# Two attentions rewritten: tiled score and context products, three-term fp32r projections, and one copy for a unit's flipped probabilities

## The chip, the cores and the metric

The kernel runs on one core of one Trainium2 chip. The metric is device microseconds of one execution. TensorE (PE) multiplies; VectorE (DVE), ScalarE (ACT) and GpSimd (POOL) work on elements; SyncE (SP) issues most DMA transfers. Each engine takes its own instructions in order, and they wait for each other through semaphores.

## The reference, cut to what matters

A tensor of 4 images, 512 channels and 16x16 pixels goes through an image attention, a row convolution, an attention and a mixture of experts (layer 2), and an attention with a feed-forward block and a mixture of experts (layer 3). The change concerns the two attentions in the middle. Each image is a sequence of 256 tokens of 512 numbers, and there are 16 heads of 32:

```python
t = t + _L2_attn_ref(_ln_t(t), ...)       # qkv = h @ Wqkv.T + b; softmax(q k' / sqrt(32)) v; @ out_w.T + out_b
t = t + _L2_ffn_ref(_ln_t(t), ...)
t = t + _L3_attn_ref(_ln_t(t), ...)       # layernorm (scale, shift), causal attention, Wo + bo, then gelu feed-forward
t = t + _L3_ffn_ref(_ln_t(t), ...)
```

## The kernel before

Tokens lie on 128 partitions: an image is two token tiles `t` of 128. An attention loops over the four images `b`, and in each over eight units `n`: unit `n` is a token tile (`n // 4`) and a group of four heads (`n % 4`). Everything is float32. On TensorE a unit is:

- `scores`: per head one product of 128 queries by 256 keys. The queries lie in `qz`, in which VectorE's `queries_out` has written each group four times, masked by head (`headmask`), so that the contraction over all 128 partitions picks one head. The causal layer adds a bf16 mask product per head, and its first token tile has 128 keys only.
- `flips`: eight transposes of 128x128 that turn the probabilities `PR` around, into PSUM banks 4 and 5.
- `mixes`: per head and key tile one product with the flipped probabilities as the loaded operand and 32 columns of `V` as the streamed one, into bank 6.

VectorE finds the maxima (`tops`), copies the flipped probabilities bank by bank (`flipped`), and divides a token tile's context by its sums (`context`). ScalarE takes the exponentials (`exps`), which also give the sums. When a token tile is done, TensorE flips its context (`context_flip`), ScalarE copies it (`context_out`), and TensorE multiplies it by the output weights (`project`); VectorE adds it to the rows (`residual`).

Between the units of one image and of the next stand the next image's `maps` (queries and keys, from the normed and flipped rows `xnt`) and `values`; they have PSUM banks of the scores and of the flips, so no unit runs beside them. Rows of the next image are normed (`stats`, GpSimd's `roots`, `norm`) and flipped (`rows_flip`) during the units. The loop over images is a hardware loop for three images, and the last image is written out behind it. In layer 3, VectorE first adds the experts' results to the rows (`combine`), which are loaded from `ytok` by `load_back`; the rows `OB` and `VB` follow on the same queue, and GpSimd's `attention` waits for them before its first `roots`.

The dense layers and the experts of this kernel already multiply in fp32r: each operand is split into a rounded part (ScalarE's copy) and the rest (VectorE's difference), and three of the four partial products are summed (`parted`).

Of the kernel before, what the change touches and what calls it, by code (L numbers as in the profile page):

```python
# [25 lines left out]
F32 = mybir.dt.float32  # L26
F32R = mybir.dt.float32r
# [7 lines left out]
P = 128  # L35
# [78 lines left out]
def build(nc, a):  # L114
    ctx = ExitStack()
    with ctx:
# [8 lines left out]
        WC = sb("WC", [P, 8192])  # L125
        R = sb("R", [P, NT, D])
        H = sb("H", [P, NT * D])
        SC = sb("SC", [P, 5120])
# [16 lines left out]
        wk = sb("wk", [P, NT, K3])  # L145
        mx = sb("mx", [P, 32])
# [35 lines left out]
        xnt = chunks(XT[:, 0:KC * PIX])  # L182
        kT = chunks(XT[:, 1024:1024 + KC * PIX])
        V = chunks(XT[:, 2048:2048 + 2 * D], 2)
        qz = WAB[:, 8192:12288].rearrange("p (g h n) -> p g h n", g=NG, h=HPG)
        PR = SC[:, 0:2048].rearrange("p (u h n) -> p u h n", u=2, h=HPG)
        PT = SC[:, 2048:3072].rearrange("p (s h j n) -> p s h j n", s=2, h=2, j=2)
        ctxn = SC[:, 3072:3584]
        ctxT = chunks(SC[:, 3584:4096])
# [3 lines left out]
        wo_2 = chunks(WAB[:, 6144:8192])  # L193
        w_3 = [chunks(WC[:, 2048 * n:2048 * n + 2048]) for n in range(4)]
# [69 lines left out]
        def sems(prefix, names):  # L264
# [3 lines left out]
        att = sems("att", "var rstd xn tp xnt qk qe ke v ve s nm e t pt ctx cn ct cte y d res")  # L268
# [11 lines left out]
            2: dict(causal=False, q=lambda k, g: wqkv_2[:, k, P * g:P * g + P], k=lambda k, g: wqkv_2[:, k, D + P * g:D + P * g + P],  # L280
                    v=lambda k: wqkv_2[:, k, 2 * D:3 * D], o=lambda k: wo_2[:, k, :], qb="qb2", kb="kb2"),
            3: dict(causal=True, q=lambda k, g: w_3[0][:, k, P * g:P * g + P], k=lambda k, g: w_3[1][:, k, P * g:P * g + P],
                    v=lambda k: w_3[2][:, k, :], o=lambda k: w_3[3][:, k, :], qb="zero", kb="zero"),
# [17 lines left out]
        AT = {2: 0, 3: 1}  # L301
        NORM = {2: 0, 25: 1, 3: 2}
# [11 lines left out]

# [20 lines left out]
        def _(sp):  # L336
# [13 lines left out]
            sp.dma_start(base_gu, a["base_gu"].rearrange("(k p) n -> p k n", p=P)).then_inc(ld_base, 16)  # L350
# [32 lines left out]
            def load_back(l):  # L383
# [6 lines left out]
                for t in range(NT):  # L390

                    b = t // 2 if l == 3 else min(t // 2, 1)
                    sp.dma_start(yk[l][:, t], src[t * P:t * P + P, :, :]).then_inc(cmb[f"y{b}"], 16)
# [5 lines left out]

            store_rows(2)  # L400
            slots_in(2)

            sp.wait_ge(tok_a, NT // 2)
            sp.wait_ge(tok_d, NT // 2)
# [9 lines left out]
            sp.wait_ge(att["res"], HEAD + NT)  # L414
# [158 lines left out]
        def _(pe):  # L573
# [78 lines left out]
            def attention(l):  # L652
# [6 lines left out]
                def rows_flip(b, t, first=False):  # L659
# [4 lines left out]
                    elif not first:  # L664
                        pe.wait_ge(s["res"], HEAD + 2 * (b - 1))
# [1078 lines left out]
```

## Time and profile before

| what | us |
|---|---|
| three runs: median (lowest to highest) | 2076.84 (2076.18 to 2079.25) |
| profiled execution: span from first to last instruction | 2075.0 |
| TensorE matmul busy | 1890.8 (91%) |
| TensorE weight load busy | 1560.6 (75%) |
| VectorE busy | 1000.1 (48%) |
| ScalarE busy | 676.9 (33%) |
| GpSimd busy | 326.2 (16%) |

The profiled execution's own time is its span and what lies around it; the median of the runs stands 1.8 us above the span. The unmasked attention lies between 190 and 471.5 us of the span, the causal one between 1009.4 and 1314.4. A matmul's duration in a row counts its way through the array too, so instructions that follow each other overlap in the rows, and the price of one is the distance between two starts. PEclk is the granted TensorE clock as a share of 2.4 GHz.

### The profile page before, as it was taken

Reading aid. Unit: us, or ns where it says so; the run is one execution under the profiler, and the core shown is the slowest. Engines: PE = TensorE matmul, PEld = TensorE weight load, DVE = VectorE, ACT = ScalarE, POOL = GpSimd, SP = SyncE. Lnnn points to the kernel's source line nnn. Section 1 sums busy time; section 2 is a strip of 40 time slices with the busy share of each in tenths; the row PEclk is TensorE's granted clock in tenths of the full one; section 3 lists DMA queues with packets and bytes.
Section 4 is the critical chain, followed back from the end, with each engine's and each line's share of the span. In section 5 each row is a group of like instructions: output and inputs, shape, how many; then the busy total and the mean of one; then the engine's idle time right before and its main releaser. Section 6 shows DMA issues by size and latency. Waiting matters only on the chain.

```text
span 2075.0 us, 32399 instructions
## 1 busy us (share of the span) xinstructions
PE 1890.8 (91%) x9724; PEld 1560.6 (75%) x9725; DVE 1000.1 (48%) x1641; ACT 676.9 (33%) x1437; POOL 326.2 (16%) x410
## 2 busy tenths in 40 slices
PE   8998999998998999999489999499989998999992
PEld 3897787876886888888367777388868777898971
DVE  2233554555455444555244555534355554545665
ACT  1210322233323323343122332344433233334441
POOL 0000000000040222222110110400000061434430
PEclk9999999999999999999779999699999999999995
DMA  7000000001023443535710001000050004545566
GB/s 306 0 0 0 1 0 0 0 1 41 1 92 142 153 152 106 192 147 187 261 48 1 0 0 41 1 1 0 1 208 1 0 1 124 188 145 174 198 210 228
DMA packets 75302, 173.89 MB, mean 84 GB/s; under 512 B 16192, under 2 KB 22496, under 8 KB 69600
## 3 DMA queue, kind: packets, MB, share of 16 engines
q1 hardware_dynamic: 63968, 141.45, 19.1%
q0 software_dynamic: 11264, 31.53, 4.5%
q8 instruction: 41, 0.67, 0.1%
q14 instruction: 29, 0.24, 0.0%
HBM read 150.87 MB, written 22.08 MB: 83 GB/s over the span
## 4 chain that ended last, share of the span: by engine, by line
PE 80%; DVE 10%; DMA 3%; issue 3%; ACT 2%; POOL 1%; DVEq 1%; SPq 1%; ACTq 0%; POOLq 0%
PE PS L577 31%; PE PS L878 16%; PE PS L898 9%; PE PS L840 8%; PE PS L581 5%; PE PS L635 5%; PE PS L690 4%; DVE R L1277 2%; DMA WC<-in_e_gu 1%; DVE SC L1408 1%; PE PS L589 1%; DVE SC L1340 1%; DVE XL L1415 1%; DVE WE L1603 1%; DVE stat L1260 1%
## 5 line engine op out<-in xcount | busy, mean ns | idle before, releaser
L878 PE MATMUL PS<-WE,XE 128*128 128x512 f32 (+1 forms) x1944 | 401.2, 364 | 8.7 <-DVE WE L1603 7.3
L878 PEld LDWEIGHTS PS<-WE,XE 128*128 128x128 f32 x1944 | 343.3, 191 | 51.0 <-issue 9.5
L577 PE MATMUL PS<-XH,GU 128*128 128x512 f32 x864 | 280.9, 394 | 12.8 <-DVE XL L1415 9.6
L581 PE MATMUL PS<-CST,SC 128*128 128x128 f32 (+1 forms) x1213 | 181.9, 287 | 81.9 <-DVE SC L1306 33.8
L581 PEld LDWEIGHTS PS<-CST,SC 128*128 128x128 f32 (+1 forms) x1213 | 150.8, 151 | 114.1 <-issue 52.6
L898 PE MATMUL PS<-WE,XE 128*128 128x512 f32 (+1 forms) x855 | 213.7, 401 | 13.3 <-DVE WE L1603 7.5
L1603 DVE TENSOR_TENSOR WE<-WC,WE 128x704 fp32r<-128x704 f32 (+2 forms) x144 | 191.6, 1371 | 65.7 <-ACT WE L1113 43.3
L840 PE MATMUL PS<-DN,HID 128*128 128x512 f32 x840 | 202.3, 390 | 3.4 <-DVE HID L1587 3.2
L577 PEld LDWEIGHTS PS<-XH,GU 128*128 128x128 f32 x864 | 164.3, 190 | 49.0 <-DVE XL L1415 9.9
L898 PEld LDWEIGHTS PS<-WE,XE 128*128 128x128 f32 (+1 forms) x855 | 157.4, 190 | 46.8 <-DVE WE L1603 8.2
L840 PEld LDWEIGHTS PS<-DN,HID 128*128 128x128 f32 x840 | 157.3, 188 | 37.5 <-DVE HID L1587 5.0
L577 PE MATMUL PS<-XL,GU 128*128 128x512 f32 x432 | 169.8, 393 | 0.0
L1005 ACT ACTIVATE SC<-PS,nm 128x256 f32<-128x256 f32 (+1 forms) x256 | 111.0, 452 | 145.2 <-DVE nm L1332 140.7
L577 PEld LDWEIGHTS PS<-XT,SC 128*128 128x128 f32 x896 | 109.5, 196 | 25.2 <-DVE SC L1340 22.4
L690 PE MATMUL PS<-XT,WAB 128*128 128x256 f32 (+1 forms) x512 | 126.6, 384 | 0.0
L577 PE MATMUL PS<-XT,SC 128*128 128x32 f32 x896 | 111.5, 278 | 15.8 <-DVE SC L1340 15.7
L1113 ACT ACTIVATE WE<-WC 128x704 fp32r<-128x704 f32 (+1 forms) x96 | 106.8, 1161 | 42.9 <-PE PS L878 25.8
L1624 DVE TENSOR_TENSOR SC<-PS,SC 128x512 f32<-128x512 f32 (+1 forms) x81 | 47.4, 607 | 150.0 <-ACT SC L1129 148.6
L1129 ACT ACTIVATE SC<-PS 128x512 f32<-128x512 f32 (+1 forms) x81 | 40.8, 531 | 223.7 <-PE PS L878 222.3
L635 PE MATMUL PS<-XT,WC 128*128 x960 | 111.2, 276 | 2.1 <-DVE XT L1244 0.4
L635 PEld LDWEIGHTS PS<-XT,WC 128*128 128x128 f32 x960 | 109.6, 192 | 3.9 <-issue 3.6
L690 PEld LDWEIGHTS PS<-XT,WAB 128*128 128x128 f32 x512 | 91.6, 204 | 17.5 <-issue 6.6
(201 smaller groups left out, 2269.8 us busy)
## 6 DMA issues: line engine op xcount, KB each, us to landing
WC<-in_e_gu SPq DMA_DIRECT2D x16, 2048.0 KB, 8.7
WC<-in_e_gu SPq DMA_DIRECT2D x32, 704.0 KB, 4.3
WC<-in_e_d SPq DMA_DIRECT2D x16, 1024.0 KB, 7.2
WC<-in_e_d SPq DMA_DIRECT2D x16, 512.0 KB, 4.1
WAB<-ytok SPq DMA_DIRECT2D x8, 1024.0 KB, 12.2
WAB<-in_s_w SPq DMA_DIRECT2D x1, 5632.0 KB, 16.6
WAB<-in_base_gu SPq DMA_DIRECT2D x1, 4096.0 KB, 23.0
xrows<-SC SPq DMA_DIRECT2D x16, 256.0 KB, 2.6
```

Of the source, the lines that this page charges most:

```text
L577: last = nc.tensor.matmul(out, lhsT, rhs, start=n == 0, stop=n == len(pairs) - 1)
L581: return nc.tensor.transpose(out, src, ident if ident_ is None else ident_)
L635: mm = nc.tensor.matmul(PS[:, o, 0:B * WW], wc_1[:, k, P * o:P * o + P], XT5[:, k, :, bass.ds(h, 1), :], start=k == 0, stop=k == KC - 1, s ...
L690: last = nc.tensor.matmul(out, qz[:, g, h, P * t:P * t + P], kT[:, g, 0:w], start=True, stop=not causal_)
L840: last = nc.tensor.matmul(PS[:, 4 + i, :], lhsT, rhs, start=f == 0 and n == 0, stop=f == nf - 1 and n == 2)
L878: last = nc.tensor.matmul(PS[:, 2 * blk + part, 0:bw], lhsT, rhs, start=k == 0 and m == 0, stop=k == KC - 1 and m == 2)
L898: last = nc.tensor.matmul(PS[:, 7, :], lhsT, rhs, start=m == 0 and p == 0, stop=m == 1 and p == len(pairs) - 1)
L1005: last = nc.scalar.activation(PR[:, n % 2, h, 0:w], two_banks(n)[:, h, 0:w], ACT.Exp, bias=nm[:, c:c + 1], scale=SCALE, accum_out=sums[:, ...
L1113: nc.scalar.activation(e_gu[l][0][:, 2 * h + k, :], e_in[l][h][:, k, :], ACT.Copy).then_inc(s[f"hi{h}"], 1)
L1277: ins = v.scalar_tensor_tensor(at, yk[l][:, bass.ds(n, 1), j, :].rearrange("p o n -> p (o n)"), wk[:, bass.ds(n, 1), j], at, ALU.mult, ALU ...
L1603: v.tensor_tensor(dst, full, high.bitcast(F32), ALU.subtract).then_inc(s[name], 1)
L1624: v.tensor_tensor(h_e[:, blk, 0:bw], PS[:, 2 * blk + 1, 0:bw], sg_e[:, blk, 0:bw], ALU.mult).then_inc(s["hh"], 1)
```

## The change

The two attentions are written anew; the rest of the kernel changes only where buffers and loads meet them.

- **Projections** (`maps`, `values`, `project`) are fp32r products of three terms, as in the dense layers: 12 instructions instead of 8 for a contraction of 512. The weights are split ahead of the attention: ScalarE copies 8 pieces of 128x1024, and GpSimd (layer 2) or VectorE (layer 3) takes the differences. The flipped rows are split by ScalarE's `columns` and VectorE's `columns_low`; in layer 3 the scaled rows go through a buffer `cols3` first. The context is split by `context_high` and `context_low`.
- **Scores** contract over the 32 partitions of one head: no masked copies (`qz` goes, `qT` is the plain queries). A unit is now two heads from each of two groups, in the order of `head`, and neighbouring products lie in different 32-row groups of the array and in different banks. In layer 3 two mask products of 256 columns come first.
- **Context** (`mixes`): `V` is the loaded operand (128x32) and the flipped probabilities (128 columns) are streamed; the result is the transposed context at partitions 32q of bank 6 (`tile_position`), so `context_flip` and `context_out` go.
- **Division by the sums** moves ahead of the flips: VectorE's `weights` scales the four 128x256 blocks of a unit in place.
- **Flipped probabilities** are copied by ScalarE, one instruction over both banks.
- **Order**: the next image's `maps` and `values` are cut into jobs of one bank (bank 7), one job per unit, between `scores` and `mixes`; `kT`, `qT` and `V` are doubled. Rows are normed two images ahead. All loops over images are written out.
- **Loads**: `base_gu` and `fw1` come in four pieces, the last one after the last projection (the split weights lie in their place); `OB` and `VB` for layer 3 are loaded after layer 2's attention; ScalarE waits for the last product of layer 2's experts before it splits layer 3's weights.

The diff, cut to its core:

```diff
+        def head(n, slot):
+            pair, rows = n % NG // 2, n % 2
+            return 2 * pair + slot % 2, 2 * rows + slot // 2
...
+            sp.wait_ge(att["v"], HEAD + 2 * B)
+            for k in range(KC - 1):
+                sp.dma_start(base_gu[:, k, :], up[k]).then_inc(ld_base, 16)
+            sp.wait_ge(att["y"], HEAD + 2 * B)
+            sp.dma_start(base_gu[:, KC - 1, :], up[KC - 1]).then_inc(ld_base, 16)
             store_rows(2)
+            sp.wait_ge(att["res"], HEAD + NT)
+            sp.dma_start(OB[:, :], a["fb2"].partition_broadcast(P)).then_inc(ld_rows3, 16)
+            sp.dma_start(VB[:, :], a["bo3"].partition_broadcast(P)).then_inc(ld_rows3, 16)
...
+            for i in range(8):
+                pool.wait_ge(att["wh"], HEAD + i + 1)
+                nc.gpsimd.tensor_tensor(att_low[2][i], att_raw[2][i], att_high[i].bitcast(F32), ALU.subtract).then_inc(att["wl"], 1)
             attention(2)
...
+                def maps(b, w, pair, bank):
+                    for h in range(2):
+                        g = 2 * pair + h
+                        last = product(PS[:, bank, PIX * h:PIX * h + PIX], [one for k in range(KC) for one in parted(
+                            (w(0, k, g), xnt[0][:, k, :]), (w(1, k, g), xnt[1][:, k, :]))])
+                    last.then_inc(s["qk"], 1)
...
+                    if u >= 2:
+                        pe.wait_ge(s["e"], HEAD + u - 1)
+                    if causal_:
+                        for r in range(2):
+                            nc.tensor.matmul(two_banks(n)[:, 2 * r:2 * r + 2, P * t:P * t + P], identb[:, :],
+                                             causalb[:, :].unsqueeze(1).to_broadcast([P, 2, P]), start=True, stop=False, skip_group_check=True)
+                    for h in range(2):
+                        for r in range(2):
+                            g, q = head(n, 2 * r + h)
+                            rows = slice(HD * q, HD * q + HD)
+                            last = nc.tensor.matmul(two_banks(n)[:, 2 * r + h, 0:w], qT[b % 2][rows, g, P * t:P * t + P],
+                                                    kT[b % 2][rows, g, 0:w], start=not causal_, stop=True, skip_group_check=causal_)
...
+                    pe.wait_ge(s["pt"], HEAD + u + 1)
                     for f in range(2):
+                        for j in range(keys(causal_, t)):
+                            for hh in range(2):
+                                group, q = head(n, 2 * hh + f)
+                                c = HD * (HPG * group + q)
+                                last = nc.tensor.matmul(PS[HD * q:HD * q + HD, 6, P * group:P * group + P], V[b % 2][:, j, c:c + HD],
+                                                        PT[:, f, hh, j, :], start=j == 0, stop=j == keys(causal_, t) - 1,
+                                                        tile_position=(0, HD * q))
...
+                for u in range(UNITS * b0, end):
+                    b, n = u // UNITS, u % UNITS
+                    flips(u)
+                    if u + 2 < end:
+                        scores(u + 2)
+                    job(b, n)
+                    mixes(u)
+                    job_after(b, n)
...
+                def flipped(u):
+                    w = keys(causal_, u % UNITS // NG)
+                    act.wait_ge(s["t"], HEAD + u + 1)
+                    src = PS[:, 4:6, :].rearrange("p f (h j n) -> p (f h) j n", h=2, j=2)
+                    nc.scalar.activation(PT.rearrange("p f h j n -> p (f h) j n")[:, :, 0:w, :], src[:, :, 0:w, :], ACT.Copy).then_inc(s["pt"], 1)
...
+                    flipped(u)
+                    if nxt and n in (0, 1):
+                        columns(b + 1, n, 7)
+                    if u + 2 < end:
+                        exps(u + 2)
+                    if nxt and n in (4, 5):
+                        keys_out(b + 1, n - 4, 7)
...
+                def weights(u):
+                    n = u % UNITS
+                    w = P * keys(causal_, n // NG)
+                    dve.wait_ge(s["e"], HEAD + u + 1)
+                    own(v.reciprocal(slots_of(rinv, n), slots_of(sums, n)))
+                    for h in range(HPG):
+                        g, q = head(n, h)
+                        c = HEADS * (n // NG) + HPG * g + q
+                        ins = v.tensor_scalar(PR[:, n % 2, h, 0:w], PR[:, n % 2, h, 0:w], rinv[:, c:c + 1], None, ALU.mult)
+                    ins.then_inc(s["pn"], 1)
...
+                    if u + 1 < end:
+                        weights(u + 1)
+                    if n == 0 and b > b0:
+                        context_low(b - 1, 1)
+                    if n == NG:
+                        context_low(b, 0)
+                    if u + 2 < end:
+                        tops(u + 2)
+                    rest(b, n)
```

`job(b, n)` is the next image's `rows_flip` for n = 0 and 1, a half of the queries' `maps` for 2 and 3, of the keys' for 4 and 5, and `values` of one token tile for 6 and 7. `job_after` is `project` of the second token tile of the image before for n = 0 and of this image's first one for n = 5. `rest(b, n)` is VectorE's part of them.

## Rows read from the trace of the kernel before

**Rows 1.** Windows: each engine's busy time between two projections; PEclk: granted clock.

```profile
290.50:319.50 29.00, 29.00 (x199) 25.81 (x197) 20.00 (x33) 14.88 (x59) 4.13 (x6) 1.00 0.00 0
...
1136.00:1164.70 28.70, 25.60 (x172) 20.96 (x170) 20.01 (x38) 14.73 (x65) 7.50 (x16) 0.94 0.00 0
```

**Rows 2.** Timeline, unmasked attention: start, duration, engine, instruction [idle before <-releaser].

```profile
197.40 16.90 PE L577 MATMUL PS<-XT,WAB 128*128 128x256 f32 x64 [0.69 <-ACT XT L982]
...
226.63 1.63 PE L581 MATMUL PS<-CST,SC 128*128 128x128 f32 x8 [2.01 <-ACT SC L1005]
...
260.58 1.86 PEld L577 LDWEIGHTS PS<-XT,SC 128*128 128x128 f32 x16 [0.59 <-DVE SC L1340]
260.58 1.97 PE L577 MATMUL PS<-XT,SC 128*128 128x32 f32 x16 [0.35 <-DVE SC L1340]
...
262.39 1.07 PE L581 MATMUL PS<-CST,SC 128*128 128x128 f32 x8
...
273.04 7.07 PE L577 MATMUL PS<-XT,WAB 128*128 128x256 f32 x32
279.95 7.03 PE L577 MATMUL PS<-WAB,XT 128*128 128x512 f32 x16
...
424.38 1.04 PE L581 MATMUL PS<-CST,SC 128*128 128x128 f32 x8
...
470.81 0.69 DVE L1355 TENSOR_TENSOR R<-PS,R 128x512 f32<-128x512 f32 x1 [6.83 <-PE PS L577]
```

**Rows 3.** Timeline, causal attention: first map, first flips, last image.

```profile
1042.35 15.98 PE L577 MATMUL PS<-XT,WC 128*128 128x256 f32 x64 [1.60 <-ACT XT L985]
...
1070.52 1.11 PE L581 MATMUL PS<-CST,SC 128*128 128x128 f32 x4 [2.71 <-ACT SC L1005]
...
1269.39 0.60 PE L581 MATMUL PS<-CST,SC 128*128 128x128 f32 x4
...
1313.74 0.69 DVE L1355 TENSOR_TENSOR H<-PS,H 128x512 f32<-128x512 f32 x1 [6.83 <-PE PS L577]
```

**Rows 4.** Chain of waits, fp32r products: start, duration, what.

```profile
502.91 5.44 PE PS L577 x24
...
1807.54 3.87 PE PS L878 x24
```

**Rows 5.** Groups by line and shape: xcount | busy us, mean ns | idle.

```profile
L581 PE MATMUL PS<-CST,SC 128*128 128x128 f32 x1158 | 176.3, 289 | 80.5 <-DVE SC L1306 33.8 <-DVE SC L1408 20.3 <-DVE XL L1415 8.6
...
L1331 DVE TENSOR_REDUCE mx<-PS 128x4 f32<-128x1024 f32 x48 | 58.7, 1223 | 31.8 <-PE PS L690 20.9 <-PE PS L692 10.8
...
L1076 ACT ACTIVATE GU<-WAB 128x1024 fp32r<-128x1024 f32 x38 | 39.7, 1045 | 0.0
...
L1340 DVE COPY SC<-PS 128x256 f32<-128x256 f32 x32 | 12.1, 418 | 3.6 <-PE PS L581 2.9 <-DVE mv L1296 0.7
...
L1332 DVE TENSOR_SCALAR nm<-mx 128x4 f32<-128x4 f32 x64 | 11.6, 181 | 7.8 <-DVE mx L1331 2.5
...
L1306 DVE TENSOR_SCALAR SC<-R,mv,rstd 128x512 f32 x12 | 6.5, 543 | 0.7 <-DVE mv L1296 0.7
...
L1345 DVE RECIPROCAL rinv<-sums 128x16 f32<-128x16 f32 x16 | 3.9, 244 | 0.0
```

**Rows 6.** Timeline, ScalarE: first and last instruction of one unit's exponentials.

```profile
255.84 0.47 ACT L1005 ACTIVATE SC<-PS,nm 128x256 f32<-128x256 f32 x1 [2.36 <-DVE nm L1332]
...
257.56 0.21 ACT L1005 ACTIVATION_READ_ACCUMULATOR SC<-PS,nm 128x1 f32 x1
```

**Rows 7.** Timeline, start of the causal attention.

```profile
1019.88 1.54 DVE L1277 SCALAR_TENSOR_TENSOR R<-WAB,wk,R 128x512 f32<-128x512 f32 x2 [9.79 <-DMA WAB<-ytok]
...
1024.82 0.18 DVE L1296 BATCH_NORM_AGGREGATE mv<-stat 128x2 f32<-128x6 f32 x1
1030.99 0.23 POOL L464 TENSOR_SCALAR rstd<-mv 128x1 f32<-128x1 f32 x1 [19.08 <-DMA VB<-in_bo]
...
1034.30 0.55 DVE L1304 TENSOR_SCALAR H<-R,mv,rstd 128x512 f32<-128x512 f32 x1 [9.29 <-POOL rstd L473]
```

More of the change, by code:

```diff
@@ L666, in rows_flip @@
                     for k in range(KC):
-                        last = flip(PS[:, 7, P * k:P * k + P], xn[:, t, P * k:P * k + P])
+                        last = flip(PS[:, bank, P * k:P * k + P], xn[:, t, P * k:P * k + P])
                     last.then_inc(s["tp"], 1)
-                def maps(b, w, bank):
-                    for g in range(NG):
-                        product(PS[:, bank + g // 2, PIX * (g % 2):PIX * (g % 2) + PIX],
-                                [(w(k, g), xnt[:, k, :]) for k in range(KC)]).then_inc(s["qk"], 1)
@@ L676, in values @@
-                def values(b):
-                    for t in range(2):
-                        product(PS[:, 4 + t, :], [(xnt[:, k, P * t:P * t + P], A["v"](k)) for k in range(KC)]).then_inc(s["v"], 1)
-                def scores(b, n):
-                    t, g = n // NG, n % NG
+                def maps(b, w, pair, bank):
[4 more added lines that the diff above has]
+                    last.then_inc(s["qk"], 1)
@@ L682, in scores, with values @@
+                def values(b, t, bank):
+                    tok = slice(P * t, P * t + P)
+                    product(PS[:, bank, :], [one for k in range(KC) for one in parted(
+                        (xnt[0][:, k, tok], A["v"](0, k)), (xnt[1][:, k, tok], A["v"](1, k)))]).then_inc(s["v"], 1)
+                def scores(u):
+                    b, n = u // UNITS, u % UNITS
+                    t = n // NG
                     if n == 0:
-                        pe.wait_ge(s["qe"], HEAD + NG * b + NG)
@@ new lines, in attention @@
+                rows_flip(b0, 0, 7)
+                rows_flip(b0, 1, 6)
+                pe.wait_ge(s["xl"], HEAD + 2 * b0 + 2)
+                weights_in(2)
+                maps(b0, A["q"], 0, 4)
+                maps(b0, A["q"], 1, 5)
+                weights_in(4)
+                maps(b0, A["k"], 0, 7)
+                maps(b0, A["k"], 1, 6)
+                weights_in(6)
+                pe.wait_ge(s["qe"], HEAD + 2 * b0 + 1)
+                values(b0, 0, 4)
+                scores(UNITS * b0)
@@ L967, in _ @@
                                          bias=small("lb", k)).then_inc(row_fb, 1)
+            act.wait_ge(ld_a2, 64)
+            for i in range(8):
+                nc.scalar.activation(att_high[i], att_raw[2][i], ACT.Copy).then_inc(att["wh"], 1)
             for i in range(0, NT, 2):
@@ new lines, in attention @@
+                if l == 3:
+                    weights_low(0, 4)
+                for t in range(2):
+                    stats(b0, t)
+                norm(b0, 0)
+                norm(b0, 1)
+                columns_low(b0, 0, 7)
+                columns_low(b0, 1, 6)
+                if l == 3:
+                    weights_low(4, 8)
+                queries_out(b0, 0, 4)
+                queries_out(b0, 1, 5)
+                for t in range(2):
+                    stats(b0 + 1, t)
+                for t in range(2):
+                    norm(b0 + 1, t)
```

462 lines of the change are left out of this document (230 added, 232 removed).

## The prediction

> **What bounds the kernel now.** I read the windows view first, on one stretch between two projections of each attention, to see which engine has no room [rows 1]. In the unmasked attention TensorE is busy for all 29.0 us of such a stretch at full granted clock, VectorE for 20.0 and ScalarE for 14.9; in the causal one TensorE has 25.6 of 28.7. So the price of an image is the sum of its TensorE instructions. I then read the timeline of TensorE for what one instruction costs back to back [rows 2]. A float32 product is two instructions. A context product streams only 32 columns, yet 16 of them take from 260.58 to 262.39, 0.113 us each, as a 128x128 flip does (eight in 1.07, one alone 0.29 [rows 5], so (1.07 - 0.29)/7 = 0.11): they cost their weight load. A 256-column one costs 0.216 (32 from 273.04 to 279.95), a 512-column one about 0.43 (16 in 7.03). So 128 columns stream in 0.108 and cost 0.11 either way.
>
> One image of the unmasked attention before, in TensorE instructions: maps 64 x 0.216 = 13.8, values 16 x 0.43 = 6.9, projections 6.9, scores 64 x 0.216 = 13.8, flips of probabilities 64 x 0.113 = 7.2, flips of rows and of the context 16 x 0.113 = 1.8, context products 128 x 0.113 = 14.5. Sum 64.9 us. The trace has 424.38 - 226.63 = 197.8 for three images, 65.9 each [rows 2]: the sum explains the period. The causal layer needs (1269.39 - 1070.52)/3 = 66.3 [rows 3].
>
> **The change, part by part.**
>
> *Projections in fp32r, three terms.* 24 such 512-column instructions take 5.44 us in the dense layer, 0.227 each, and 24 of 352 columns take 3.87, 0.161 [rows 4]. The line through the two gives 0.121 at 256 columns; it can't be below the 0.113 of a weight load, so this is nearly a row. Per image: maps 96 x 0.121 = 11.6, values and projections 24 x 0.227 = 5.4 each.
>
> *Flips.* Those of the context go (the context is born transposed); row flips 8 x 0.113 = 0.9, probabilities 7.2. Plain work together: 11.6 + 5.4 + 5.4 + 0.9 + 7.2 = 30.5 us.
>
> *Tiled products.* Scores now contract over 32 rows, context products make 32 columns from a stream of 128. In sequence they are no cheaper: 64 x 0.216 = 13.8 and 128 x 0.11 = 14.1, together 27.9, against 13.8 + 14.5 before. 
>
> *Changes of shape.* Each unit goes from whole array (flips) to row tiles (scores) to whole array (the next image's job) to column tiles (context) and back: 4 x 8 = 32 per image. The rows never change shape, so again bounds: 0, or the 0.18 us by which an instruction outlasts its turn (0.29 for a flip that comes every 0.11), or that and an exposed weight load (16 loads take 1.86 us behind one another [rows 2], 0.12 a load, and at most 0.2 for one alone), 0.36. I take 0.20, near the middle: 6.4 us. The Trainium skill, "TensorEngine Tiling (Array Packing)", section Key Properties, says that a change of tiling mode drains TensorE, which speaks against this change; at the 0.18 by which an instruction outlasts its turn that rule makes 5.8 an image.
>
> An unmasked image is then 30.5 + 16.7 + 6.4 = 53.6 us of TensorE. The causal one: flips 48 x 0.113 = 5.4, so 28.7 plain, masks 16 x 0.12 = 1.9, scores 32 x 0.11 + 32 x 0.216 and context 96 x 0.11, 21.0 x 0.6 = 12.6, changes 6.4: 49.6. There ScalarE's columns grow (four scaled pieces, then a rounding copy, then VectorE's difference), and all hold bank 7, which the projection that follows needs; that holds TensorE about 2 us at the first unit and 1 or 2 later: 53.
>
> *The other engines.* ScalarE takes the flipped copy: one of 1024 columns; the nearest row is 1.045 us for that size from SBUF, so 1.03 to 1.2 [rows 5]. It is behind the scores and the job (over 1.2 us) except in a layer's last image, where about 0.2 would show. VectorE loses the two copies of a unit and the masked queries, and gains four scalings of 256 columns in place and a reciprocal (0.24). A 512-column scaling takes 0.54, a 256-column copy from PSUM 0.42, so each is between 0.27 and 0.42; I take 0.28, 1.4 a unit. This makes a new loop: exponentials (255.84 to 257.77, 1.93 us [rows 6]), then scalings 1.4, then VectorE's next maxima (1.22 + 0.18 + 0.05), which stand behind them in its order, then the next exponentials; three handovers of 0.1 make 5.1 us a unit, 41 an image. That is below TensorE's 53.6 while the next image's projections fill it, and above its 3.5 a unit in the last image.
>
> **The sum.** Unmasked layer. From first map to first probability flip: before 226.63 - 197.40 = 29.2; now maps 11.6, values 5.4, two scores 2.6, and the last maxima, exponentials and scalings that nothing covers, 3.1: 22.7, saves 6.5. Three coupled images: before 197.8; now 3 x 53.6 - 2.7 (the first has no projection of an image before it) + 2 for waits = 160, saves 37. Last image: before 424.38 to 471.5 = 47.1; now 41 + 5 for the last projection and the statistics on VectorE = 46, saves 1. Together 44. Causal layer: 28.2 to 22.5 saves 6; 198.9 to 3 x 53 = 159 saves 40; 1269.39 to 1314.4 = 45.0 to 44 saves 1. Together 47.
>
> Start of the causal layer [rows 7]: the statistics are done at 1025.0, but GpSimd stands until 1030.99 for the VB row, which SyncE queues behind eight ytok loads. The change loads it an attention earlier. GpSimd's chain takes 3.3 us a tile (1030.99 to 1034.30). It then starts with the first tile's statistics, halfway from 1019.88 to 1025.0, 1022.4, and ends the second tile near 1029.1; norm, flips and columns take the 4.7 that they take now (1034.30 + 3.3 to 1042.35), the rounding and VectorE's difference add 1.5: first map at 1035.4 for 1042.35, saves 7. The weight split is hidden: eight ScalarE copies (8 x 1.05 [rows 5]) and the first four differences run in the 9.8 us in which VectorE waits for ytok; uncovered they would cost 8.4 and one difference more. In the unmasked layer the split lies beside the second pass of the row convolution, whose loop is on TensorE and VectorE alone; but VectorE's difference delays the first map by 0.8. The last quarter of base_gu (and of fw1) now waits for the last projection; the dense layer's first product stands behind the norms, flips and rounding of eight tiles anyway, so 0 here; uncovered it costs a 1 MB load. SyncE's waits for the last values and projection stand ahead of `store_rows` and `slots_in`, which need the later norms and routing anyway; ScalarE's new wait for the experts' last product holds up the split alone; its flipped copy waits for the flips with the unit after next's exponentials behind it, which need VectorE's maxima for longer: 0 each. In both last images TensorE will idle one or two us a unit; after 2.01 us of idleness the eight flips at 226.63 took 1.63 instead of 1.07 [rows 2], and a causal stretch with 3 us of idleness was granted 0.94 of 2.4 GHz [rows 1], so I charge 5.
>
> 44 + 47 + 7 - 1 - 5 = 92. The profiled span is 2075.0 and the median 2076.84, 1.8 more: 2075 - 92 + 1.8 = 1985 us.
>
> **Rivals.**
> 1. *The tiles run in turn.* 11.2 us an image come back in the one layer and 8.4 in the other, some 65 over the coupled images and starts: 2050, still faster. For it: no row shows overlap; against: nothing in the rows that the pairs share.
> 2. *The clock falls (the other side).* If the tiled instructions and short gaps leave the granted clock of the attentions low, TensorE's 53 us grow with its inverse; at a mean clock of 0.81 (53.6/66) the coupled images save nothing; the 15 us saved elsewhere are gone at 0.78, from where the change loses; at 0.7 an image takes 76, 6 x 10 more than before where I counted 77 less: 2120. For it: 0.94 already in a causal stretch with 3 us of idleness [rows 1]; against: 1.00 wherever the gaps are short, and here whole-array work fills over half of every unit.
> 3. *The changes of shape cost nothing.* 6.4 x 6 and a little: 1945.
> 4. *The scaling loop sets the pace.* If a 256-column scaling costs the 0.54 of a 512-column one, the loop is 6.2 a unit; coupled images keep their 53, the last ones and the short second units lose 20: 2005.
>
> **Chances.** Forecast 0.58 (its own range 1960 to 2015); tiles in turn 0.16; clock, or another loss that eats it all, 0.10; free changes of shape 0.09; scaling loop 0.07. The range takes in 1 and most of 3: 1952 to 2050. Faster by over 0.2% (4 us, about what a measurement can tell here) 0.88, within 0.02, slower 0.10.
>
> **What would show it.** Time from flip to flip of two coupled images of 53 to 54 us with TensorE still full; score pairs starting together, 8 in some 1.1 us; a gap near 0.2 at each change of shape; no VB wait at the start of the causal layer; last images paced by ScalarE and VectorE. Score instructions every 0.216 us, or a granted clock below 0.9 in coupled images, would make it wrong.

## The result, and the profile after

The changed kernel takes 1961.28 us (median; 1959.81 to 1968.79) against 2076.57 (2076.18 to 2079.25) for the kernel before in the same comparison: ratio 0.9448, 95% interval 0.9427 to 0.947. The forecast was 1985 with a range of 1952 to 2050. The profiled span is 1959.3 us for 2075.0: 115.7 less, where the sum of the steps said 92.

The timeline of TensorE in the unmasked attention (start, duration, engine, line, instruction, number, idle time before and its releaser): first map, first flips, one full unit of a coupled image, one with values, and the flips that begin images 1 and 3. L736 are the score products, L766 the context products, L614 flips, L610 projections.

```profile
196.47 13.32 PE L610 MATMUL PS<-XE,WE 128*128 128x256 f32 x96 [1.41 <-DVE XE L1408]
...
220.40 1.94 PE L614 MATMUL PS<-CST,SC 128*128 128x128 f32 x8 [2.79 <-DVE SC L1439]
...
243.17 1.09 PE L614 MATMUL PS<-CST,SC 128*128 128x128 f32 x8
244.19 1.13 PE L736 MATMUL PS<-XT,WAB 32*128 32x256 f32 x8
245.25 3.13 PE L610 MATMUL PS<-XE,WE 128*128 128x256 f32 x24
248.31 1.07 PE L766 MATMUL PS<-SC,WAB 128*32 128x128 f32 x16
249.31 1.09 PE L614 MATMUL PS<-CST,SC 128*128 128x128 f32 x8
...
258.60 1.03 PE L614 MATMUL PS<-CST,SC 128*128 128x128 f32 x8
...
260.63 3.03 PE L610 MATMUL PS<-WE,XE 128*128 128x512 f32 x12
263.59 1.07 PE L766 MATMUL PS<-SC,WAB 128*32 128x128 f32 x16
...
270.62 1.09 PE L614 MATMUL PS<-CST,SC 128*128 128x128 f32 x8
...
274.90 0.73 PE L610 MATMUL PS<-WE,SCR 128*128 128x512 f32 x2 [0.54 <-DVE XE L1408]
...
371.63 1.09 PE L614 MATMUL PS<-CST,SC 128*128 128x128 f32 x8
...
416.03 0.69 DVE L1450 TENSOR_TENSOR R<-PS,R 128x512 f32<-128x512 f32 x1 [4.77 <-PE PS L610]
```

Read it by differences of starts. A full unit is 6.14 us (243.17 to 249.31): flips 1.02, scores 1.06, maps 3.06, context 1.00, with no idle time in it. From the flips of one image to those of the next it is (371.63 - 270.62)/2 = 50.5 us, where [rows 2] gave 65.9. The first image, which has no projection of an image before it, takes 50.2 (220.40 to 270.62) all the same, as TensorE runs slowly at its start (below, under the clock). The next fence is the causal attention: first combination of the experts' rows, GpSimd's first root, first map, first flips, the last image's first flips and the last residual.

```profile
965.05 1.54 DVE L1368 SCALAR_TENSOR_TENSOR R<-WAB,wk,R 128x512 f32<-128x512 f32 x2 [4.60 <-DMA WAB<-ytok]
967.74 0.67 POOL L494 TENSOR_SCALAR rstd<-mv 128x1 f32<-128x1 f32 x1 [9.83 <-DVE mv L1393]
...
981.38 0.80 PE L610 MATMUL PS<-XE,WE 128*128 128x256 f32 x2 [2.98 <-DVE XE L1408]
...
1006.21 1.12 PE L614 MATMUL PS<-CST,SC 128*128 128x128 f32 x4 [4.01 <-DVE SC L1439]
...
1157.61 0.66 PE L614 MATMUL PS<-CST,SC 128*128 128x128 f32 x4
...
1199.57 0.69 DVE L1450 TENSOR_TENSOR H<-PS,H 128x512 f32<-128x512 f32 x1 [5.64 <-PE PS L610]
```

GpSimd now waits for VectorE's statistics and not for the VB row, as it did in [rows 7]. The stages between these rows, against those of [rows 2, 3, 7]:

| stage | before | after | less | forecast |
|---|---|---|---|---|
| start to flips of the tokens (before: 186.26) | 186.26 | 184.55 | 1.7 | 0 |
| to the first map, unmasked | 11.1 | 11.9 | -0.8 | -0.8 |
| first map to first flips | 29.2 | 23.9 | 5.3 | 6.5 |
| three coupled images | 197.8 | 151.2 | 46.5 | 37 |
| last image | 46.4 | 44.4 | 2.0 | 1 |
| to the first combination | 549.1 | 549.0 | 0.1 | 0 |
| to the first map, causal | 22.5 | 16.3 | 6.1 | 7 |
| first map to first flips | 28.2 | 24.8 | 3.3 | 6 |
| three coupled images | 198.9 | 151.4 | 47.5 | 40 |
| last image | 44.4 | 42.0 | 2.4 | 1 |
| rest | 761.3 | 759.7 | 1.5 | 0 |
| charge for the clock | | | in the rows above | -5 |

The windows view of the first four pieces of the unmasked layer's first coupled image, of its three coupled images and its last image, and of the three coupled images of the causal one (us; busy time of PE, PEld, DVE, ACT, POOL with numbers of instructions; granted clock; DMA share; GB/s):

```profile
220.40:227.17 6.77, 6.77 (x36) 4.73 (x37) 3.41 (x8) 3.43 (x11) 0.00 (x0) 0.51 0.01 2
...
220.40:371.63 151.23, 149.61 (x1213) 120.05 (x1213) 88.33 (x216) 82.24 (x243) 8.26 (x12) 0.98 0.01 1
371.63:416.60 44.97, 34.86 (x278) 26.24 (x276) 24.95 (x64) 21.16 (x59) 0.00 (x0) 0.92 0.18 71
...
1006.21:1157.61 151.40, 142.49 (x1116) 113.50 (x1117) 86.01 (x228) 78.79 (x265) 15.84 (x32) 0.96 0.00 1
```

Coupled images are still TensorE's in the unmasked layer: busy for 149.6 of 151.2 us at a clock of 0.98. In the causal layer TensorE stands idle for 8.9 of 151.4 us, 3 an image, most of it waiting for the split columns of the next image's rows. Last images are not TensorE's. One period of them on VectorE and ScalarE, and the line view's mean of a scaling and of a copy of the flipped probabilities:

```profile
383.40 0.18 DVE L1435 RECIPROCAL rinv<-sums 128x4 f32<-128x4 f32 x1 [2.00 <-ACT SC L1081]
383.62 1.14 DVE L1439 TENSOR_SCALAR SC<-SC,rinv 128x256 f32<-128x256 f32 x4
...
384.68 1.22 DVE L1428 TENSOR_REDUCE mx<-PS 128x4 f32<-128x1024 f32 x1
...
386.13 0.47 ACT L1081 ACTIVATE SC<-PS,nm 128x256 f32<-128x256 f32 x1 [1.85 <-DVE nm L1429]
...
388.17 0.18 DVE L1435 RECIPROCAL rinv<-sums 128x4 f32<-128x4 f32 x1 [0.60 <-ACT SC L1081]
```

```profile
L1439 DVE TENSOR_SCALAR SC<-SC,rinv 128x256 f32<-128x256 f32 x192 | 54.8, 349 | 1.7
L1089 ACT ACTIVATE SC<-PS 128x1024 f32<-128x1024 f32 x48 | 49.4, 1029 | 60.1 <-PE PS L614 60.1
```

The loop is the forecast one: scalings, maxima, exponentials, scalings; 4.77 us from reciprocal to reciprocal. It does not set every unit: on TensorE the flips of this image start 6.20, 3.15, 4.36, 4.69, 6.77, 6.67 and 3.15 us apart, where the long ones hold a projection or a wait for the rounded context, and the last period is that of a unit with no scores left to issue.

### The profile page after: what moved, and what is told of

Read it like the earlier page. It is cut to its first block, busy times and chain, and to the rows that moved or that the text cites. A ratio compares the mean times of both kernels' runs of the same rounds, so it can differ in the third digit from the quotient of the medians.

```text
span 1959.3 us, 32435 instructions
## 1 busy us (share of the span) xinstructions
PE 1768.0 (90%) x9980; PEld 1466.3 (75%) x9981; DVE 993.3 (51%) x1841; ACT 751.5 (38%) x1523; POOL 350.9 (18%) x418
## 4 chain that ended last, share of the span: by engine, by line
PE 76%; DVE 12%; ACT 5%; DMA 3%; issue 3%; POOL 1%; DVEq 1%; SPq 0%; POOLq 0%; ACTq 0%
PE PS L610 25%; PE PS L948 17%; PE PS L968 9%; PE PS L910 9%; PE PS L668 6%; PE PS L614 6%; PE PS L736 2%; PE PS L766 2%; ACT SC L1081 2%; DVE R L1368 2%; DVE mx L1428 1%; DVE SC L1439 1%; DVE SC L1516 1%; PE PS L622 1%; DVE XL L1523 1%
## 5 line engine op out<-in xcount | busy, mean ns | idle before, releaser
L610 PE MATMUL PS<-XH,GU 128*128 128x512 f32 x864 | 280.6, 394 | 13.9 <-DVE XL L1523 9.6
L614 PE MATMUL PS<-CST,SC 128*128 128x128 f32 (+2 forms) x1149 | 177.8, 291 | 75.1 <-DVE SC L1403 26.5
L614 PEld LDWEIGHTS PS<-CST,SC 128*128 128x128 f32 (+2 forms) x1149 | 140.2, 148 | 113.4 <-issue 39.5
L610 PEld LDWEIGHTS PS<-XH,GU 128*128 128x128 f32 x864 | 164.2, 190 | 49.9 <-DVE XL L1523 9.9
L968 PEld LDWEIGHTS PS<-WE,XE 128*128 128x128 f32 (+1 forms) x855 | 157.5, 190 | 46.4 <-DVE WE L1711 8.1
L610 PE MATMUL PS<-XL,GU 128*128 128x512 f32 x432 | 169.8, 393 | 0.0
L610 PE MATMUL PS<-XE,WE 128*128 128x256 f32 x640 | 100.1, 292 | 7.5 <-DVE XE L1408 5.7
L1695 DVE TENSOR_TENSOR HID<-SC,HID 128x512 fp32r<-128x512 f32 x70 | 48.5, 692 | 106.1 <-ACT HID L1189 106.0
L610 PEld LDWEIGHTS PS<-XE,WE 128*128 128x128 f32 x640 | 88.9, 196 | 16.6 <-DVE XE L1408 7.7
L538 POOL DMA_INDIRECT slot_dst<-choice,H x48 | 53.5, 1114 | 245.6 <-DVE H L1616 231.6
## 6 DMA issues: line engine op xcount, KB each, us to landing
WAB<-in_s_w SPq DMA_DIRECT2D x1, 5632.0 KB, 15.8
```

Source lines behind the costliest of these rows:

```text
L538: nc.gpsimd.indirect_dma_start(out=slot_dst[l], out_offset=bass.IndirectOffsetOnAxis(ap=posi[:, t, j:j + 1], axis=0), in_=choice[:, j, t:t ...
L610: last = nc.tensor.matmul(out, lhsT, rhs, start=n == 0, stop=n == len(pairs) - 1)
L614: return nc.tensor.transpose(out, src, ident if ident_ is None else ident_)
L968: last = nc.tensor.matmul(PS[:, 7, :], lhsT, rhs, start=m == 0 and p == 0, stop=m == 1 and p == len(pairs) - 1)
L1695: v.tensor_tensor(hid_l[c % 2], hid[:, c % 2, :], hid_h[c % 2].bitcast(F32), ALU.subtract).then_inc(s["hl"], 1)
```

## The experiments

Each starts from the changed kernel (one from the kernel before). Ratios are to the kernel before in the same comparison; the changed kernel's is 0.9448.

**Do tiles run side by side? Order turned.**

```diff
-    for h in range(2):
-        for r in range(2):              # scores: r picks the 32 rows
+    for r in range(2):
+        for h in range(2):
...
-    for j in range(keys(causal_, t)):
-        for hh in range(2):             # context: hh picks the 32 columns
+    for hh in range(2):
+        for j in range(keys(causal_, t)):
```

> The order of the tiled products is turned so that neighbours share a tile: score products of the same 32 rows follow each other in pairs, and the two key tiles of a head's context product follow each other. Nothing else changes. Theory (neighbours in different quarters of the array run side by side, and this is where the saving comes from): eight score instructions go from 1.06 us to between 1.7 and 1.95, sixteen context instructions from 1.0 to between 1.5 and 1.9, so 1.2 to 1.8 us a unit, and over some 44 full units of coupled images 50 to 75 us: 2012 to 2037 us. Rival (a quarter-array product is short by itself, whatever stands beside it): no change, 1959 to 1965 us.

Measured: 1970.16 us, ratio 0.948 (0.9459 to 0.9501), not the 50 to 75 us more of the theory, and some 5 above the rival's range too; the interval overlaps the changed kernel's. Eight scores still take 1.06 us (240.18 to 241.25, the same unit as above), sixteen context products 1.03 for 1.00, some 1 us over the 24 coupled units of the unmasked layer. Where the rest of the 9 us lies is not shown.

```profile
240.18 1.14 PE L736 MATMUL PS<-XT,WAB 32*128 32x256 f32 x8
241.25 3.14 PE L610 MATMUL PS<-XE,WE 128*128 128x256 f32 x24
```

Either the overlap survives two products of one quarter in a row, or there is none and the tile is short by itself. The next run puts everything in one quarter.

**All products in one quarter, and one more wait in a map.**

```diff
-    rows = slice(HD * q, HD * q + HD)
+    rows = slice(0, HD)
...
-    matmul(PS[HD * q:HD * q + HD, 6, ...], ..., tile_position=(0, HD * q))
+    matmul(PS[0:HD, 6, ...], ..., tile_position=(0, 0))
...
...                                                   # context loops turned as in the run before
+    if h: pe.wait_ge(s["xl"], HEAD + 2 * b + 2)      # between the two groups of a maps piece
```

> All score products read the same 32 rows, and all context products write the same 32 columns and partitions, so no two neighbours lie in different quarters of the array (the heads' own rows are left out, the result is another one); and each maps piece gets one more wait in its middle, for an event long past. Theory N (neighbours in different quarters run side by side, and in the turned order two of them were still in flight): eight score instructions go from 1.06 to 1.9 us, sixteen context instructions from 1.0 to 1.9: some 1.8 us a unit, 2030 to 2040 us. Theory S (such an instruction is short by its shape): 1.06 and 1.0 to 1.03 us as they were, 1960 to 1973 us. The wait: if a piece's fixed 0.2 us comes from the wait at its head, a maps piece goes from 3.06 to 3.2 or 3.3 us; if it comes from a change of shape or of number format, it stays at 3.06.

Measured: 2033.14 us, ratio 0.9789 (0.9757 to 0.9822). The total is not comparable in full, as the experts' routing follows the attention's output; the rows are:

```profile
247.53 1.99 PE L738 MATMUL PS<-XT,WAB 32*128 32x256 f32 x8
249.45 3.12 PE L610 MATMUL PS<-XE,WE 128*128 128x256 f32 x24
252.50 1.93 PE L768 MATMUL PS<-SC,WAB 128*32 128x128 f32 x16
254.37 1.09 PE L614 MATMUL PS<-CST,SC 128*128 128x128 f32 x8
```

Scores 1.92 for 1.06, context 1.87 for 1.00: theory N. A quarter's product is not short by itself; another quarter at work halves it. A quarter of the array goes with the 32 partitions that its products read or write, so the run does not tell these two apart. That is 1.72 us a unit, 41 us over the 24 coupled units of the unmasked layer alone. The turned order kept the scores' 1.06, so the overlap needs no strict alternation; how two instructions meet there is not shown. The maps piece keeps 3.05 us with the extra wait: the fixed price of a piece is not that of its wait.

**Scores issued twice.**

```diff
+    for h, r in [(h, r) for _ in range(1 if causal_ else 2) for h in range(2) for r in range(2)]:
```

> The unmasked layer's score products of each unit are issued twice in a row (the second time over the same results). Theory A (the tiles overlap fully and a change of shape costs about 0.2 us): the second eight instructions pay no change, 0.85 us more a unit, steps of 1.9 us; 24 coupled units and the start make 22, the last image up to 4: 1983 to 1988 us. Theory B (eight score instructions take five turns of 0.216 us and the change of shape is free): 1.06 to 1.08 us more a unit, steps of 2.1 to 2.15 us: 1988 to 1994 us.

Measured: 1985.89 us, ratio 0.9556 (0.9535 to 0.9577).

```profile
244.23 2.00 PE L736 MATMUL PS<-XT,WAB 32*128 32x256 f32 x16
246.16 3.13 PE L610 MATMUL PS<-XE,WE 128*128 128x256 f32 x24
```

Sixteen take 1.93 us, so eight more cost 0.87, 0.109 each: half of the 0.216 that one takes in turn. Of the 1.06 us a fixed 0.19 is paid once. Theory A.

**Job ahead of the scores.**

```diff
     flips(u)
+    job(b, n)
     if u + 2 < end:
         scores(u + 2)
-    job(b, n)
```

> In each unit the next image's job stands ahead of the scores, right behind the flips, so both whole-array pieces are neighbours: three changes of shape a unit in place of four. Theory A (a change costs about 0.2 us): 48 coupled units x 0.2 = 9.6 us less, 1951 to 1953 us. Theory B (changes are free): no change. Rival C (scores that come three us later make the exponentials and the scalings late, which shows where the job is only four row flips): up to 1 us more in two units of an image, 12 us more, which would hide A's gain or end at 1970 us.

Measured: 2051.17 us, ratio 0.9868 (0.9847 to 0.989): 90 us lost, far beyond rival C.

```profile
239.87 3.12 PE L610 MATMUL PS<-XE,WE 128*128 128x256 f32 x24 [1.24 <-DVE WAB L1415]
...
270.11 1.03 PE L614 MATMUL PS<-CST,SC 128*128 128x128 f32 x8
271.05 3.00 PE L610 MATMUL PS<-WE,XE 128*128 128x512 f32 x12
273.98 1.13 PE L736 MATMUL PS<-XT,WAB 32*128 32x256 f32 x8
...
276.04 1.09 PE L614 MATMUL PS<-CST,SC 128*128 128x128 f32 x8
```

I missed a queue. VectorE empties bank 7 (`queries_out`, L1415) behind the maxima of the scores, and those now wait for scores that stand behind the job. The next job needs that bank: 1.24 us of idle time in the units of the queries, 2.21 and 3.23 where ScalarE empties it. That makes 26 us of idle time in the coupled images of the unmasked layer for 1.6 in the changed kernel, and behind the longer waits TensorE was granted 0.63 of its clock: a maps piece took 4.57 us for 3.06 (255.73 to 260.30). What the run was for can be read where nothing waits: the values unit at 270.11 takes 5.93 us against 5.99 (258.60 to 264.59) in the changed kernel. One change of shape less saved only 0.06: values behind flips, both over the whole array, still take 2.93, not the 2.72 of 12 x 0.227. That 0.21 has two ends, the flips ahead (the same shape, but float32 and not fp32r) and the scores behind (another shape). The changed kernel's start helps to part them: its first values stand behind maps of the same shape and format, its second ones behind scores, and both have scores behind them.

```profile
209.62 2.91 PE L610 MATMUL PS<-WE,XE 128*128 128x512 f32 x12
...
213.53 3.02 PE L610 MATMUL PS<-WE,XE 128*128 128x512 f32 x12
```

From start to start the first ones take 2.84 us, the second 2.95 (the scores behind them start at 212.46 and 216.48). So some 0.12 lies at the border behind the piece. At the border ahead of it, a change of format alone costs 0.09 and one of shape and format 0.11. Each of the three is one piece's price at one place.

**Projections in plain float32.**

```diff
-    parted((w(0, k, g), xnt[0][:, k, :]), (w(1, k, g), xnt[1][:, k, :]))
+    [(w(0, k, g).bitcast(F32), xnt[0][:, k, :].bitcast(F32))]      # values, projections alike
```

> The attentions' projections become one plain float32 product of the rounded parts in place of three fp32r products (the splits are still computed, the small parts are left out of the products). Theory (TensorE's work is the price of an image): sixteen 256-column instructions of 0.216 us in place of 24 of some 0.12, so a maps piece goes from 3.06 to 3.5 or 3.7 us, a values piece from 2.96 to 3.5 or 3.7, a projection from 2.9 to 3.5; 2.0 + 1.2 + 1.2 = 4.4 us an image at least, 5.4 at most, 26 to 33 over six coupled images, 4 to 8 at the two starts, 2 at the last images: 1993 to 2004 us. Rival (other engines would hold the image at its time anyway): below 1970 us. On the price of a piece's border: 3.5 us if it comes from the change between float32 and fp32r, 3.7 if it comes with every piece.

Measured: 2001.53 us, ratio 0.9635 (0.9603 to 0.9667): 40 us more, as the theory had it; 37 of them lie in the two attentions.

```profile
245.55 3.72 PE L610 MATMUL PS<-XE,WE 128*128 128x256 f32 x16
249.20 1.07 PE L770 MATMUL PS<-SC,WAB 128*32 128x128 f32 x16
```

A maps piece is 3.65 us, 16 x 0.216 and 0.19. All its neighbours are float32 too, so here the border's price comes with the change of shape.

**Two copies in place of one.**

```diff
-    nc.scalar.activation(PT[both banks], PS[:, 4:6, :], ACT.Copy).then_inc(s["pt"], 1)
+    for f in range(2):
+        ins = nc.scalar.activation(PT[:, f], PS[:, 4 + f, :], ACT.Copy)
+    ins.then_inc(s["pt"], 1)
```

> A unit's flipped probabilities are copied by two ScalarE instructions, one for each bank, in place of one over both; what waits for them is unchanged. Theory (the copy is hidden behind scores and job in coupled images; in the last images ScalarE is not in the loop that sets the pace): 0.2 us longer copies show in the last two units of a layer alone: 0 to 2 us more, 1959 to 1965 us. Rival (the copy lies on the path that sets every unit): 0.2 us for 64 units, 13 us more, 1974 us.

Measured: 1962.74 us, ratio 0.9453 (0.9421 to 0.9486). No difference that can be told: the one instruction over two banks does not carry the gain.

**The early loads alone, in the kernel before.**

```diff
-    sp.dma_start(base_gu, ...)          # at the kernel's start
...
+    sp.wait_ge(att["v"], HEAD + 2 * B)
+    sp.dma_start(base_gu, ...)
     store_rows(2)
+    sp.wait_ge(att["res"], HEAD + NT)
+    sp.dma_start(OB[:, :], ...); sp.dma_start(VB[:, :], ...)      # were behind load_back(2)
```

> The kernel before with two of the change's transfers alone: the rows OB and VB are loaded when the unmasked attention has ended, and base_gu is loaded at that attention's end in place of the kernel's start. Theory (the causal attention's start waits for VB, the kernel's start for transfers that share the engines with base_gu): GpSimd's wait of 19.08 us goes, first map 6 us earlier after the first combination (22.5 to 16.3 us), kernel's start up to 1.7 us earlier: 6 to 8 us less than before. Rival (the ytok rows set that start, whatever VB does): no change.

Measured: 2076.05 us, ratio 0.9986 (0.9967 to 1.0005): no gain that can be told, though the interval still holds one of up to 6.9 us. The profiled execution took 2080.38, 4.3 above the median.

```profile
1019.46 1.54 DVE L1278 SCALAR_TENSOR_TENSOR R<-WAB,wk,R 128x512 f32<-128x512 f32 x2 [8.97 <-DMA WAB<-ytok]
1022.15 0.79 POOL L465 TENSOR_SCALAR rstd<-mv 128x1 f32<-128x1 f32 x1 [9.84 <-DVE mv L1297]
...
1140.00 1.08 PE L578 MATMUL PS<-XT,SC 128*128 128x32 f32 x8 [2.27 <-DVE SC L1341]
1145.99 1.92 PE L578 MATMUL PS<-XT,SC 128*128 128x32 f32 x8 [2.33 <-DVE SC L1341]
...
1314.28 0.69 DVE L1356 TENSOR_TENSOR H<-PS,H 128x512 f32<-128x512 f32 x1 [6.83 <-PE PS L578]
```

The wait for VB is gone and the first map came at 1034.43, 15.0 us after the first combination instead of 22.5. Then the attention took 279.9 us from there to its last residual, where [rows 3] gave 271.4. Its context products waited 2.3 us for VectorE's copies twice in each of the first three images, where the kernel before shows one such wait in the second and one in the third. TensorE's idle time over the attention is 24.8 us for 16.8 in the kernel before, and all of the 8 us more stands before these products. So in this execution the gain was given back there; in the changed kernel, which has no such copies on VectorE, it stayed, as the table shows. Why VectorE's copies came later is not settled. The kernel's start was no earlier (flips of the tokens at 186.59): the 1.7 us of the table is not base_gu's. The same flips came between 185.22 and 186.08 in the runs that start from the changed kernel, so it is scatter for the most part.

**Maxima ahead of scalings in the last images, then scores ahead of flips too.**

```diff
+    if last_image: tops(u + 2)          # VectorE
     weights(u + 1)
-    tops(u + 2)
```

> In the last image of each layer VectorE takes the maxima of the unit after next ahead of the scalings of the next unit. Theory (the loop of exponentials 1.95, reciprocal and scalings 1.35, maxima 1.4 sets 4.7 us a unit there): maxima then run beside the exponentials, what is left is a chain of two units of some 7.2 us, 3.6 to 3.8 us a unit, 1 us less for six units in two layers: 10 to 13 us less, 1948 to 1951 us. Rival (TensorE's chain from flips over the copy to the context products sets the pace): no change.

Measured: 1986.23 us, ratio 0.9554 (0.9535 to 0.9574), slower than the changed kernel.

```profile
388.49 1.09 PE L614 MATMUL PS<-CST,SC 128*128 128x128 f32 x8 [1.67 <-DVE SC L1439]
...
393.44 1.10 PE L614 MATMUL PS<-CST,SC 128*128 128x128 f32 x8 [1.68 <-DVE SC L1439]
```

The old loop was broken, and a new one closed: flips, scores behind them, maxima, scalings, flips: 4.95 us (388.49 to 393.44) for 4.77. That alone is some 2 us; the last images took 10.7 and 11.9 us more than in the changed kernel. The rest stands mostly where context products wait for VectorE's rounding of the context before (`context_low`), which is now behind the maxima too, and in the slow stretches that follow, in which TensorE was granted 0.6 to 0.7 of its clock:

```profile
378.18 1.34 PE L766 MATMUL PS<-SC,WAB 128*32 128x128 f32 x16 [3.39 <-DVE ctxT_low L1444]
```

The unit that holds this wait and a projection takes 10.97 us for 6.20. So the scores must come first on TensorE:

```diff
+    if last_image: scores(u + 2)        # TensorE; VectorE as above
     flips(u)
-    scores(u + 2)
...
+    for f in range(2): wait, copy and release bank f by itself      # ScalarE, all units
```

> In the last image of each layer TensorE takes the scores of the unit after next ahead of the flips (they need only the exponentials that freed their banks), VectorE their maxima ahead of the next unit's scalings; and in all units ScalarE copies the flipped probabilities bank by bank, each copy and the context products behind it waiting for its own bank alone. Theory (with the maxima first, the turned order lost because the maxima waited for scores behind the flips; with the scores first, exponentials of one unit run beside scalings and maxima of the others, and what is left is TensorE's own chain: scores 1.06, flips 1.02, copies and context products 1.35): 3.5 to 3.7 us a unit in place of 4.75, six units in two layers: 12 to 15 us less, 1946 to 1950 us; coupled images as they were. Rival (the copies, now with nothing beside them, hold TensorE for longer than the old loop did): 4.7 us or more a unit, no gain.

Measured: 1953.53 us, ratio 0.9401 (0.9383 to 0.942), below the changed kernel's interval.

```profile
380.10 1.13 PE L736 MATMUL PS<-XT,WAB 32*128 32x256 f32 x8
...
382.50 1.12 PE L768 MATMUL PS<-SC,WAB 128*32 128x128 f32 x16 [0.25 <-ACT SC L1095]
383.56 1.13 PE L736 MATMUL PS<-XT,WAB 32*128 32x256 f32 x8
```

A unit is 3.46 us there (380.10 to 383.56), even a little below the 3.5 expected. The total moved by 8 us, and not by 12 to 15. Units with a projection or a rounded context keep their waits (1.11 us for the latter); and of the profiled execution's gain 6.8 us lie in the unmasked attention and only 2.3 in the causal one, where TensorE was granted 0.52 of its clock for 6.3 us behind such a wait. The copies bank by bank came in the same run, so their share is not shown.

The last run keeps this order and moves the projection as well.

> As the kernel with the scores first in the last images, and in each image's first unit the projection that is left of the image before stands in the job's place, ahead of the context products, and the flips of the next image's rows behind them. Theory (the projection waited up to 2.4 us for the row columns that held its bank; now the context products' rounding is covered by flips and scores, and the columns by the next unit): idle time of 0.5 us an image in the unmasked and some 3 us in the causal layer goes, in part into waits of the second unit: 4 to 8 us less than the kernel with the scores first. Rival (the later columns hold the second and third units instead): no change against it.

Its edit is that of the run before and the projection's move (in `job`, `project(b - 1, 1)` at unit 0; `rows_flip(b + 1, 0, 7)` behind the context products). Measured: 1951.89 us, ratio 0.9395 (0.9377 to 0.9413): the lowest time here, but not told apart from the one above, so its 4 to 8 us are not shown.

## Why the prediction came out as it did, step by step

- **What bounds it**: held. Coupled images of the unmasked layer are the sum of TensorE's pieces: maps 4 x 3.06, values 2 x 2.96, projections 2 x 2.9, flips 8 x 1.02 and 2 x 0.58, scores 8 x 1.06, context 8 x 1.00 make 49.8, and two waits of 0.18 and 0.54 the 50.5 that the rows show. In the causal layer the 2 us and the 1 or 2 later, in which the columns hold bank 7, were forecast; 3.0 an image came.
- **fp32r**: held. Twelve of 512 columns in 2.96 with their border are 12 x 0.227 and 0.24; 24 of 256 in 3.06 are 24 x 0.12 and 0.2. Undoing it costs 40 us.
- **Tiled products**: this is the term that was mis-sized. The factor was taken as 0.6 on the ground that the two instructions of a product must follow each other; the runs show 0.5: eight scores cost 0.87 and not 1.73, sixteen context products 0.81 (1.00 less a border of 0.19, which is taken from the scores) and not 1.77. So the step that failed is the rule that gave a score unit 5 of 8 turns: the runs show 4 of 8, and with the order turned as well. 64 x 0.109 and 8 x 0.81 make 13.5 us an image for the forecast 16.7, 3.2 less. In the causal layer, whose term is 12.6, the factor 0.5 gives 10.5, 2.1 less, an estimate. Together that is 16 over six coupled images, where the table shows 17 more than the forecast. The two agree in part by luck: the sum also forgot that the first causal image has no projection before it (2.9), and both first images lost about as much as that to the clock. The lower bound of the range, pairs side by side, was right. The Trainium skill, "TensorE: Matmul & The Clock Gate", section Part 3, measured 3.07 times for four row tiles, from which an estimate of 0.65 was made; two tiles run at 2.0 times here (1.73 / 0.87).
- **Changes of shape**: the size held, 0.12 (flips) to 0.24 (values) a piece against 0.20, though the total, 1961, lies between the forecast and the rival without them (1945): the missing time was mostly the tiles'. The reason held in part: a piece with other shapes on both sides pays 0.19 in float32 alone, but a change of format between whole-array pieces costs as well, 0.09 for 0.11 of shape and format in the one place that parts them. The Trainium skill, "TensorEngine Tiling (Array Packing)", section Key Properties, has TensorE drain at a change of tiling mode; the 0.19 that a float32 maps piece pays between scores and context products agrees with it. The 0.09 for a change of format has no change of shape in it, so not all of a border's price is such a drain.
- **VectorE and ScalarE**: held. Scalings at 0.285 apart (1.14 for four), 0.28 forecast; copy 1.03; the loop 4.77 for 5.1. The last images, with the last residual as the forecast counted them, are 45.1 and 42.7 for 46 and 44. That this is so close is in part luck: the forecast let the loop set all eight units, and it sets about half; units with a projection were longer, others shorter.
- **Start of the causal layer**: 6.1 for 7, the wait for VB gone. From first map to first flips only 3.3 for 6: TensorE waited 4.01 us for the first scalings, where the sum had 3.1, and the maps took 13.2 for 11.6 at a low clock.
- **Clock**: put in the wrong place. The sum priced the new pieces at the full clock and charged 5 for the last images. There the loop covers much of TensorE's slower work (granted 0.92 in the unmasked one, 0.96 before). The slow work that counts stands at the two starts. Behind 2.79 us of idle time at the unmasked one, flips, scores, four row flips and context products took 6.77 us at a granted 0.51, about the lower of the two levels, 1.2 GHz; the same pieces one unit later took 3.72 (227.17 to 230.89). The first causal unit lost some 2.7 in this way, and the 96 first maps of each layer took 13.2 for 96 x 0.121 = 11.6. That is some 9 us in all, an estimate. The kernel before paid as much at its starts (its first 64 maps took 16.7 and 15.8 us for 13.8, and its first units were slow too), so little of the difference between the two is the clock's. The rival of a falling clock is out: 0.98 in the unmasked and 0.96 in the causal coupled images, where the forecast put the loss of their gain at 0.81.
- **Rivals**: tiles in turn would have cost 1.72 us a unit; the run in one quarter shows that price and that it was not paid. Scalings of 0.54 are out.

## What to carry to other kernels

Price a tiled product by half its time when two quarters are at work, and add some 0.2 us for each piece whose neighbours have another shape; issuing a piece twice, as was done with the scores, measures both in the rows. Before moving a piece in one engine's order, follow the bank it fills to the instruction that empties it and to what that stands behind: the two reorderings that ignored this lost more than they could win. Where a loop over two engines set the pace, shifting one member helped here only when the scores that feed it were shifted too.

## What the hardware showed beyond expectation

- The overlap does not need neighbours to alternate: with pairs of products on the same 32 rows, eight score instructions took the same 1.06 us; with all on the same rows 1.92.
- A change of number format alone, from float32 flips to fp32r values over the same whole array, cost 0.09 us; a change of shape and format 0.11.
- An added wait for an event long past, in the middle of 24 products, cost nothing: 3.05 us for 3.06.
